# Gating of expert rows moved from VectorE to ScalarE and GpSimd in a four-layer attention and mixture-of-experts kernel

**Profile.** The page is one execution under the profiler, slowest core; times in us unless marked ns, Lnnn a source line. Parts: engine busy times, 40 slices in busy tenths (PEclk is TensorE's granted clock), DMA queues, the critical chain, the costliest instruction groups (busy, mean ns, idle before and its releaser), DMA issues.

```text
span 2057.7 us, 53147 instructions
## 1 busy us (share of the span) xinstructions
PE 1719.8 (84%) x15277; PEld 1305.9 (63%) x15277; DVE 1497.0 (73%) x4591; ACT 1168.2 (57%) x3374; POOL 1009.9 (49%) x1504
## 2 busy tenths in 40 slices
PE   3977999960139884799999999999999999999996
PEld 2866888850028784666666666666666666666663
DVE  2777888867861113778888888888888888888762
ACT  2866888840003332346666666666666666666665
POOL 2322333320014444436666666666666666666455
PEclk9988999975559997699999999999999999999999
DMA  5000000000114562111011101110111011101000
GB/s 180 18 17 16 23 23 22 24 17 11 23 12 85 79 80 48 25 18 23 17 21 23 23 17 21 23 23 17 22 23 23 17 22 23 23 16 22 12 5 7
DMA packets 91187, 58.81 MB, mean 29 GB/s; under 512 B 16768, under 2 KB 82688, under 8 KB 91136
## 3 DMA queue, kind: packets, MB, share of 16 engines
q1 hardware_dynamic: 84480, 44.57, 7.5%
q0 software_dynamic: 6656, 13.64, 6.5%
HBM read 44.28 MB, written 13.89 MB: 28 GB/s over the span
## 4 chain that ended last, share of the span: by engine, by line
PE 37%; DVE 20%; DVEq 18%; ACT 11%; issue 9%; DMA 3%; POOL 1%; SPq 1%; ACTq 0%; POOLq 0%
PE psP L1604 8%; DVEq L1122 8%; ACT arena L1339 7%; PE psO L1446 7%; DVEq L1112 4%; PE psR L1438 4%; PE psS L1566 3%; DVE moe L1109 2%; PE psS L1430 2%; DVE moe L1121 2%; PE psS L1594 2%; ACT pT L1236 2%; PE psR L1576 2%; PE psO L1576 2%; DVE arena L936 2%
## 5 line engine op out<-in xcount | busy, mean ns | idle before, releaser
L1604 PE MATMUL psP<-w,xsT 128*128 128x384 f16 x3072 | 542.6, 327 | 2.3 <-ACT qkv L1353 2.3
L1604 PEld LDWEIGHTS psP<-w,xsT 128*128 128x128 f16 x3072 | 300.8, 98 | 186.1 <-issue 4.1
L1339 ACT ACTIVATE arena<-psS,rwz 128x128 f32<-128x128 f32 x1024 | 275.1, 387 | 11.9 <-PE psS L1678 8.1
L712 POOL TENSOR_TENSOR arena<-arena 128x512 f32<-128x512 f32 x192 | 247.8, 1291 | 36.2 <-POOL arena L712 20.8
L1446 PE MATMUL psO<-vx,pT 128*64 128x18 f32 x4096 | 240.8, 214 | 1.5 <-ACT pT L1236 1.4
L1236 ACT COPY pT<-psR 128x512 f32<-128x512 f32 x256 | 151.8, 593 | 151.6 <-PE psR L1438 151.6
L1446 PEld LDWEIGHTS psO<-vx,pT 128*64 128x64 f32 x4096 | 228.0, 141 | 5.3 <-issue 1.5
L659 POOL DMA_INDIRECT rows_in<-h_rows,token x80 | 75.7, 946 | 242.4 <-DVE token L1053 144.5
L682 POOL TENSOR_TENSOR root<-veps,powr 128x3 f32<-128x3 f32 x70 | 62.0, 885 | 260.8 <-DVE veps L1176 260.8
L1438 PE MATMUL psR<-ident,es 128*128 128x128 f32 x1024 | 170.9, 291 | 14.8 <-ACT pT L1236 13.6
L1678 PE MATMUL psS<-wo,aoT 128*128 128x512 f16 x768 | 178.5, 382 | 0.9 <-DVE aoT L1219 0.9
(11 more groups left out here) (300 smaller groups left out, 3387.4 us busy)
## 6 DMA issues: line engine op xcount, KB each, us to landing
ctok<-in_ctx_dram SPq DMA_DIRECT2D x128, 64.0 KB, 1.8
vdup<-in_ctx_dram SPq DMA_DIRECT2D x128, 64.0 KB, 3.2
expert_rows<-rows_out SPq DMA_DIRECT2D x40, 128.0 KB, 1.9
h_rows<-hres SPq DMA_DIRECT2D x32, 128.0 KB, 1.8
arena<-in_L_ffn_W_dram SPq DMA_DIRECT2D x16, 256.0 KB, 4.2
out_dram<-result SPq DMA_DIRECT2D x64, 64.0 KB, 2.4
fetched<-expert_rows,fetch_row POOLq DMA_INDIRECT x128, 3.5
rows_in<-h_rows,token POOLq DMA_INDIRECT x80, 4.2
```

The lines of the kernel that those rows point to most:

```text
L712: pool.tensor_tensor(z[:, 0:4, :], z[:, 0:4, :], z[:, 4 * c:4 * c + 4, :], ALU.add).then_inc(z_half, 1)
L1339: w = act.activation(z[:, e, :], psS[:, c, (e % 4) * DM:(e % 4 + 1) * DM], ACT.Copy, scale=rwz[:, off % 2, e:e + 1])
L1604: w = pe.matmul(psP[:, 0:3 * DM], xsT[:, buffer, x_part, e, :], w16[:, w_part, e, :], start=(e == 0 and part == 0), stop=(e == E1 - 1 and ...
```

**Old kernel.**

- median of 3 runs: 2060.5 us
- profiled execution: 2059.42 us, span 2057.7 us
- PE busy: 1719.8 us (84%)
- VectorE (DVE) busy: 1497.0 us (73%)
- ScalarE (ACT) busy: 1168.2 us (57%)
- GpSimd (POOL) busy: 1009.9 us (49%)
- last loop, 1200 to 1400 us: busy PE, DVE, ACT, POOL: 191.58, 171.94, 129.96, 130.96 us
- last loop, granted TensorE clock from 1000 to 1960 us: 1.00

**Task.**

```
x = x + tanh(g_xattn[0]) * attention0(layernorm(x), ctx, ctx)      # 16 heads, projections
x = x + tanh(g_ffn[0])   * ffn0(layernorm(x))                      # 8 experts, top 2, capacity 1280
x = x + tanh(g_xattn[1]) * banded_attention1(layernorm(x), ctx, ctx)
x = x + tanh(g_ffn[1])   * ffn1(layernorm(x))                      # 16 gated experts of attention

# the end of ffn0, which the change touches:
out = zeros.at[tok].add(y * gate)        # each token: up to two expert rows, each times its gate
out = out + hidden_states
return layer_norm(out, gamma, beta)
```

**Modification.** The two multiply-and-add instructions of VectorE are gone. ScalarE multiplies the two fetched rows of tile n+5 by their gates at the very end of its step n. GpSimd adds `hres` and both products in its step n, between the copy of `hn` and the fetch. `moe` gets a second row for that. The loops of ScalarE and GpSimd start one step earlier (GpSimd then fetches only tile 0 ahead of it), and VectorE waits for `moe_s`, and for `x2_s` a little earlier, ahead of `weigh`.

```diff
-        moe = sb("moe", [P, DM])
+        moe = sb("moe", [P, 2, DM])
...
             def step(k, off):
                 n = number(k, off)
-                after(pool, variances, n + 5)
-                pool.tensor_tensor(root[:, :], veps[:, :], powr[:, 0:3], ALU.pow).then_inc(roots, 1)
+                if k is not None or off >= -4:
+                    after(pool, variances, n + 5)
+                    pool.tensor_tensor(root[:, :], veps[:, :], powr[:, 0:3], ALU.pow).then_inc(roots, 1)
...
                     pool.tensor_copy(tile(hres, k, off), hn[:, :]).then_inc(h_kept, 1)
+                if k is not None or 0 <= off + 5 < T:
+
+                    after(pool, moe_n, n + 5)
+                    after(pool, merged, n + 6)
+                    pool.sem_inc(taken, 1)
+                    pool.tensor_tensor(moe2[:, :], tile(hres, k, off + 5), moe[:, 0, :], ALU.add).then_inc(moe_h, 1)
+                    after(pool, moe_h, n + 6)
+                    pool.sem_inc(taken, 1)
+                    pool.tensor_tensor(moe2[:, :], moe2[:, :], moe[:, 1, :], ALU.add).then_inc(moe_s, 1)
                 if k is not None or 0 <= off + 6 < T:
                     fetch(k, off + 6)
...
-            for i in range(2):
-                fetch(None, i)
-            run_steps(pool, -4, T - 1 + SUM_LAG, -SUM_LAG, 6, step_both)
+            fetch(None, 0)
+            run_steps(pool, -5, T - 1 + SUM_LAG, -SUM_LAG, 6, step_both)
...
                 m = n - E_LAG
-                if has(4):
-
-                    gt = tile(gate, k, off + 4)
-                    dve.wait_ge(fetched_s[off % 2], (n + 4 - off % 2) * 16 + 32)
-                    dve.scalar_tensor_tensor(moe[:, :], fetched[:, off % 2, 0, :], gt[:, 0:1], tile(hres, k, off + 4), ALU.mult, ALU.add)
                 if has(1):
                     maxima(T + n + 1)
                 dve.drain()
                 if has(1):
                     shift_scores(T + n + 1, (off + 1) % 2)
+                if has(4):
+                    after(dve, moe_s, n + 5)
+                if has(3):
+
+                    after(dve, x2_s, 2 * n + 8)
                 if has(1 - E_LAG):
                     weigh(k, off - E_LAG + 1)
-                if has(3):
-
-                    after(dve, x2_s, 2 * n + 8)
-                if has(4):
-                    dve.scalar_tensor_tensor(moe2[:, :], fetched[:, off % 2, 1, :], gt[:, 1:2], moe[:, :], ALU.mult, ALU.add).then_inc(merged, 1)
                 dve.drain()
...
                         act.copy(dst, v).then_inc(vx_w, 1)
 
-            run_steps(act, -4, T + 4, -5, 2, step)
+                if has(5):
+
+                    j = (off + 1) % 2
+                    act.wait_ge(fetched_s[j], (n + 5 - j) * 16 + 32)
+                    after(act, moe_s, n + 5)
+                    gt = tile(gate, k, off + 5)
+                    act.activation(moe[:, 0, :], fetched[:, j, 0, :], ACT.Copy, scale=gt[:, 0:1])
+                    act.activation(moe[:, 1, :], fetched[:, j, 1, :], ACT.Copy, scale=gt[:, 1:2]).then_inc(merged, 1)
+
+            run_steps(act, -5, T + 4, -5, 5, step)
```

More of the change, by code:

```diff
@@ L364, in build @@
         moe_n = sem("moe_n")
+        moe_h = sem("moe_h")
+        moe_s = sem("moe_s")
         squares_s = sem("squares_s")
@@ L402, in build @@
                   searched, counted, taken, *w_in, rT_ps, rT_sb, hid_ps, hid_sb, yrow_ps,
-                  yrow_sb, *rows_out_s, marked, marks_used, fetch_idx, merged, moe_n, x2_s, squares_s, norm_s, *vdup_s, g_in, g_ex,
+                  yrow_sb, *rows_out_s, marked, marks_used, fetch_idx, merged, moe_n, moe_h, moe_s, x2_s, squares_s, norm_s, *vdup_s, g_in, g_ex,
                   xs_s, xsT_p, xsT_s, xsT_lo, qkv_p, qkv_s, qkT_p, qkT_s, sc_p, sc_m, pr_e, rwz_s, prT_p, prT_s, ao_p, ao_s, ao_lo, z_p, z_s,
```

**Outcome.** The edit cost 4.9% of the run time.

The changed kernel takes 2159.98 us (median of 4 runs, 2157.61 to 2162.84) against 2058.36 us of the kernel before in the same comparison: ratio 1.0494, 95% interval 1.0469 to 1.0518, 101.6 us slower.

The account below looks back on a forecast made before the run. A new ring through ScalarE and GpSimd was to bound the last loop: 19.9 us, 1.25 above the 18.65 us step, over 53 steps about +67 us, so 2127 us, between 2085 and 2195.

Parts of the forecast that it names:

- a ring within a step: Last loop: GpSimd waits for ScalarE's products, then adds, fetches, combines; only then may ScalarE begin the next step's weighted parts.
- The count of steps: Steps 6 to 58, which both combine and add: 53 steps, together about +67 us (+24 low, +170 high).
- the length of the ring: Last loop: terms sum to 21.9 us, 19.1 with two terms shrunk; expected 19.9, 1.25 us above the step.
- ScalarE's stretch: First weighted parts to end of ScalarE's copies: 9.34 us, some 0.9 of it a wait for VectorE that could vanish.
- products: ScalarE's two products at the end of its step: 0.28 us each, 0.56 us in all.
- adds: Two GpSimd adds of 0.46 us each with a gap of 0.18: 1.1 us.
- fetch: GpSimd's fetch after the adds, 1511.39 to 1514.72 before the change: 3.33 us.
- summing: GpSimd's combining, from the fetch to the end of zsum: 7.54 us, about 1.9 of it a collision.
- this collision: VectorE's big multiply holds L715 by about 1.9 us; it will fall beside the fetch, and part will stay in the ring.
- the shortest ring of 19.1 us: The ring's length with both the collision and ScalarE's wait for VectorE gone.
- The relief of VectorE: 1.77 us at L1109 and 0.8 at L1121 leave VectorE; at most about 40 to 50 us in all return.
- The strongest way to the other side: Fetch and combining shrink, ring stays below TensorE's work: about 2035 us; chance of faster by over 0.3% 0.09.

**Why the prediction was right on the direction and the mechanism, and short on the size.**

**The cause: a new wait closes a ring within a step. Right.** The prediction said that the change adds an order: GpSimd now waits for the end of ScalarE's step before it adds, fetches and sums, and ScalarE may not start its next weighted parts before that summing is done. The measured cost is 101.6 us (2159.98 us, ratio 1.0494). With all the work of the change kept and only the fetch put ahead of the wait, the kernel took 2050.18 us, 110 us less and 9 us less than before the change. With no work moved at all, and only a wait for ScalarE's last copies put ahead of GpSimd's fetch in the kernel before, it took 2121.4 us, 62 us more. So the place of the wait, ahead of the fetch, is the main cause: it makes a ring of 20.56 us where a step took 18.72. The added products and adds (0.72 and 1.04 us a step) are also in the kernel that is 9 us faster than before; they cost time here as parts of a ring that is longer than the step.

**The size: 66.5 us forecast, 101.6 measured; the time of 2127 us missed by 33, inside the range of 2085 to 2195.** The count of steps held: 53 steps at 20.53 us in place of 18.72 are 96 us more. The step that failed is the length of the ring, put at 19.9 us and measured at 20.56. Its terms, forecast and measured: ScalarE's stretch 9.34 (or 0.9 less) and 8.33; products 0.56 and 0.72; adds 1.1 and 1.04; fetch 3.33 and 4.41; summing 7.54 (or 1.9 less) and 5.68; two handovers between engines, not priced, 0.38. The mis-sized terms are the fetch, which VectorE's big multiply held for 1.08 us, and the handovers. The prediction had seen that this collision would leave the fourth summing instruction (L715) and fall beside the fetch, and that instruction indeed fell from 2.56 to 0.72 us. But above the shortest ring of 19.1 us it allowed only 0.8 us, where the held fetch took 1.08, the handovers 0.38 and the products 0.16 more than forecast. Two rows of the step before the change show the fetch unheld and the multiply:

```profile
1513.76 0.94 POOL L675 DMA_INDIRECT fetched<-expert_rows,fetch_row  x1 [0.30 <-issue]
...
1518.60 2.44 DVE L1088 TENSOR_TENSOR arena<-hres,rw 128x2048 f32 x1
```

After the change the second indirect DMA instruction took 2.02 us beside a multiply of 2.28. By the page "SBUF — State Buffer" of the Trainium skill, section "SBUF: two separate sides", a VectorE instruction with two SBUF inputs and a GpSimd instruction that reads SBUF contend for a shared port pair, an exclusive lock that whichever starts first keeps for all of its duration. By that rule the cost of a collision is about what is left of the multiply when the GpSimd instruction starts; the trace agrees: 1.97 us were left and the summing instruction took 1.84 longer before, 1.20 us were left and the DMA instruction took 1.08 longer after.

**The relief of VectorE: real but small.** The prediction put what could come back at 40 to 50 us at most. With the fetch ahead of the wait the kernel gained 9 us in all: the step fell from 18.72 to 18.37 us, with TensorE busy 193.4 us of 200. VectorE's own busy time fell by more, from about 16.1 to 13.9 us a step (171.94 and 150.83 us in 200); that the step hardly followed says that with the fetch ahead something other than VectorE sets it. Most of the 1.77 us of its first merging instruction had been a hold, too: in the kernel with the wait alone the same instruction runs clear of GpSimd's sums and takes 0.35 us. The strongest way to the other side, the ring staying below TensorE's work at about 2035 us, did not come: even with the fetch ahead the ring measured 18.33 us and the kernel took 2050.18.

**What closes the ring has two parts, and the prediction named one.** It said that the single buffer of the weighted parts closes it, through zsum. With a second buffer for them the kernel took 2124.24 us, so cutting this wait alone gives back 36 us of the 102. What holds the other 66 is open in part. Behind this wait the trace shows a second, unforeseen one: GpSimd's summing, now late in the step, holds up VectorE's small instructions (1.24 us for 0.36 and 0.72 for 0.17), which delays nomax, the router's exponential on ScalarE (92.1 us of waiting in 43 steps, 2.1 us a step against 0.9 before the change) and the twelve weighted parts behind it. This second part is read from the trace and was not isolated: moving the exponential behind the weighted parts, with two buffers, gave 2123.56 us, no gain, but the move made TensorE wait 71.5 us for VectorE's xsT in place of 16.5, with a granted clock of 0.97 in the last loop in place of 1.00; with one buffer the same move took 2204.73 us.

**The profile's own chain misled.** It gave ScalarE's wait of 4.5 us a step to VectorE's rwz. That ended 0.03 us after zsum and belongs to another tile; with two buffers the same weighted parts started 2.65 us before rwz was made, and with the wait alone, where they still follow zsum by 0.11 us, 0.24 us before it.

**What to carry to other kernels.**

Moving work off the busiest engine adds handovers between the others. Before judging the work moved, list for each new wait what stands behind it in program order on the waiting engine and follow that list until it comes back to the engine waited for; if it returns within one step, add up its terms and compare them with the step. Put everything that doesn't need the awaited value ahead of the wait: here one move of the fetch was worth 110 us. Where the profile names a releaser, check in the code that its count is the one waited for, above all when two events end within some hundredths of a microsecond.

**What the runs showed of the hardware.**

- GpSimd's indirect DMA instruction is itself held by a VectorE instruction on SBUF, not only its sums. It takes 0.94 us with no multiply beside it, 2.02 us beside the 2.28 us multiply after the change, and 2.83 us where the two started 0.27 us apart, early in the loop of the kernel before (multiply from 843.99, DMA instruction from 844.26). In both cases it ends 0.82 us after the multiply does. The page "SBUF — State Buffer" of the Trainium skill, section "SBUF: two separate sides", says that GpSimd cannot write the descriptors of its DMAs while VectorE runs an instruction in a two-port mode. The multiply here is a float32 tensor_tensor; the same page, under "Who interferes with whom", says that this operation has no two-port mode, and infers that it leaves the writing of descriptors alone. The measurement decides: the DMA instruction was held, by 1.08 and 1.89 us. Which part of it waited no run shows.
- The hold works both ways: VectorE's multiply has a mean of 3780 ns in the kernel with the wait alone, against 2282 ns after the change. In one step of the former it starts at 1514.95, while an indirect DMA instruction of GpSimd runs and 0.64 us ahead of the first large sum (1515.59 to 1516.88), takes 4.08 us and ends 2.15 us after that sum.
- The hold is not a fixed cost of a kernel. It sat in GpSimd's fourth sum (L715) before (2.56 us for 0.72), in the indirect DMA after the change, and in one of the three large sums (3.11 us for 1.27) with the fetch ahead.
